# Third layer of a coupling network with stationary weights, logits on TensorE, and a new order of the second half

**Profiler page.** One profiled execution on the slowest core, in us unless ns is written; L12 is line 12 of the kernel. 1 busy time (PEld: TensorE's weight loads), 2 busy tenths in 40 slices (PEclk: granted clock), 3 DMA queues, 4 the chain that ended last, 5 costly groups with the idle time before them and its releaser, 6 DMA issues. The chain is left out here.

```text
span 851.2 us, 13841 instructions
## 1 busy us (share of the span) xinstructions
PE 783.6 (92%) x4368; PEld 619.6 (73%) x4368; DVE 581.7 (68%) x1403; ACT 502.6 (59%) x1148; POOL 418.8 (49%) x525
## 2 busy tenths in 40 slices
PE   4699999999999999999999878999999999999962
PEld 3478888888888888888888755666666766666641
DVE  3578788787877877878878733456666566655564
ACT  2366656575666565656656435556666576766643
POOL 4747635554375366454742013445555555556341
PEclk9699999999999999999999989989999899999975
DMA  7000111011001100110000062000000000001001
GB/s 202 0 2 1 50 50 45 6 51 50 27 26 50 50 26 27 50 51 25 25 2 2 1 217 81 1 25 26 25 26 25 26 26 26 26 25 51 26 25 50
DMA packets 34571, 32.45 MB, mean 38 GB/s; under 512 B 3524, under 2 KB 34244, under 8 KB 34500
## 3 DMA queue, kind: packets, MB, share of 16 engines
q1 hardware_dynamic: 34500, 31.56, 11.6%
HBM read 16.88 MB, written 14.68 MB: 37 GB/s over the span
## 5 line engine op out<-in xcount | busy, mean ns | idle before, releaser
L385 POOL TENSOR_TENSOR rope_a<-x_all,cos_sb 128x384 f32<-128x384 f32 x60 | 61.1, 1018 | 187.9 <-ACT x_all L510 185.5
L557 ACT ACTIVATE x_all<-scores_ps,neg_max 128x384 f32<-128x384 f32 (+7 forms) x128 | 95.0, 745 | 51.2 <-DVE neg_max L681 50.9
L583 DVE TENSOR_TENSOR pT_lo<-bank,pT_hi 128x512 fp32r<-128x512 f32 x192 | 102.9, 551 | 23.8 <-ACT pT_hi L510 21.8
L510 ACT ACTIVATE pT_hi<-bank 128x512 fp32r<-128x512 f32 x192 | 89.9, 492 | 42.4 <-PE bank L833 40.5
L1347 PE MATMUL cycle_ps<-h,w_sb 128*128 128x512 f32 x192 | 94.9, 631 | 10.3 <-ACT h L1118 8.3
L681 DVE TENSOR_REDUCE neg_max<-scores_ps 128x1 f32<-128x384 f32 (+7 forms) x128 | 94.4, 748 | 6.6 <-PE scores_ps L806 6.5
L833 PE MATMUL bank<-ident,x_all 128*128 128x128 f32 x576 | 85.9, 274 | 1.3 <-DVE pT_lo L583 0.7
L1168 DVE TENSOR_TENSOR x0T_lo<-made_ps,x0T_hi 128x512 fp32r<-128x512 f32 x32 | 21.9, 686 | 95.4 <-ACT x0T_hi L1083 95.4
L833 PEld LDWEIGHTS bank<-ident,x_all 128*128 128x128 f32 x576 | 67.2, 141 | 11.1 <-DVE pT_lo L583 1.2
L725 PE MATMUL scores_ps<-k_hi,q_hi 128*128 128x512 f32 (+1 forms) x192 | 73.6, 383 | 0.0
L725 PE MATMUL oT_ps<-pT_hi,v_hi 128*128 128x512 f32 x192 | 72.8, 379 | 0.0
(11 more groups left out here) (136 smaller groups left out, 2104.9 us busy)
## 6 DMA issues: line engine op xcount, KB each, us to landing
x_all<-x SPq DMA_DIRECT2D x16, 512.0 KB, 3.9
out<-x_all SPq DMA_DIRECT2D x16, 512.0 KB, 2.9
x<-x_all SPq DMA_DIRECT2D x12, 512.0 KB, 2.9
x_all<-x SPq DMA_DIRECT2D x6, 1024.0 KB, 7.1
x_all<-wqkv SPq DMA_DIRECT2D x1, 512.0 KB, 5.1
sin_sb<-sin_t SPq DMA_DIRECT2D x1, 512.0 KB, 7.0
cos_sb<-cos_t SPq DMA_DIRECT2D x1, 256.0 KB, 5.7
x<-wo SPq DMA_DIRECT2D x1, 256.0 KB, 5.4
```

What stands on the lines that cost most here:

```text
L510: return nc.scalar.activation(out, in_, ACT.Copy)
L557: nc.scalar.activation(probs[u % 2][:, k, 0:keys], scores_ps[k % 2][:, 0:keys], ACT.Exp, bias=neg_max[:, u * G + k:u * G + k + 1], accum_o ...
L583: return dve.tensor_tensor(out, whole, hi.bitcast(F32), ALU.subtract)
```

**Old kernel.**

- median of 3 runs: 848.66 us (848.32 to 855.57)
- profiled execution: its time / its span: 852.7 us / 851.2 us
- PE busy, whole span: 783.6 us (92%)
- DVE / ACT / POOL busy, whole span: 581.7 (68%) / 502.6 (59%) / 418.8 us (49%)
- 600 to 800 us: PE / DVE / ACT / POOL busy: 191.6 / 128.0 / 134.3 / 112.3 us
- granted clock, 600 to 700 / 700 to 800 us: 0.95 / 0.98
- POOL L1067, h3 times w4: 34.9 us, x48, 727 ns each
- DVE L1194, sum to the logits, 600 to 800 us: 12.3 us, x30, 410 ns each

**Task.**

```python
x = x + attention(layernorm(x))
h = layernorm(x)
gf = sigmoid(mlp3(h.mean(axis=1)))          # global net, one value per batch element
out = h
for _ in range(3):                           # three cycles
    t = gelu(out @ w1 + b1)                  # 256 -> 256
    t = gelu(t @ w2 + b2)                    # 256 -> 128
    t = gelu(t @ w3 + b3)                    # 128 -> 64
    tf = sigmoid(t @ w4 + b4)                # 64 -> 1, one logit per token
    coupling = 0.1 + adaptive_range * (0.7 * gf + 0.3 * tf - 0.5) * 2
    out = out + coupling * twist(out)        # twist permutes four blocks of 64, with signs
x = x + out
```

**Patch.** The third layer holds w3 (128 x 64) stationary and streams the tokens, 256 at a time: the first 256 tokens of a group go to partitions 0 to 63, the others to partitions 64 to 127. Its output has the features on the partitions, so b3 becomes the bias of the gelu, and the bias product goes. The logits are two matmuls with the gelu's output stationary and a block-diagonal w4 (128 x 2) moving; they land in free columns of the same PSUM tile, where the tanh reads them. GpSimd's product and VectorE's sum go. All four lists of steps of the second half are new; the attention's are not touched.

```diff
+HALVES = P // H3
-        self.w4_sb = sb("w4_sb", [P, H3])
+        self.w4_sb = sb("w4_sb", [P, HALVES])
+        self.b3_sb = sb("b3_sb", [P, 1])
...
 PERIODS = {
     "tensor": [
-        ("product", -1, 1), ("product", -1, 2), ("h2", -1, 0), ("product", -1, 3), ("h3", -1, 0),
-        ("h2", -2, 1), ("h2", -3, 2), ("h3", -2, 1), ("turn", 0, 0), ("turn", 0, 1), ("h3", -3, 2),
-        ("global", 0, 0), ("global", 0, 1), ("global", 0, 2), ("product", 0, 0), ("spread", -1, 1),
-        ("spread", -2, 2),
+        ("h2", -2, 1), ("h3", -1, 0), ("h2", -3, 2), ("h3", -2, 1), ("turn", 0, 0), ("turn", 0, 1),
+        ("h3", -3, 2), ("dot", -1, 0), ("global", 0, 0), ("dot", -2, 1), ("global", 0, 1),
+        ("dot", -3, 2), ("global", 0, 2), ("product", 0, 0), ("spread", -1, 1), ("spread", -2, 2),
+        ("product", 0, 1), ("product", 0, 2), ("product", 0, 3), ("h2", 0, 0),
     ],
     "scalar": [
-        ("gelu1", -3, 2), ("product", -1, 3), ("h3", -1, 0), ("h2", -2, 1), ("h2", -3, 2),
-        ("h3", -2, 1), ("turn", 0, 0), ("turn", 0, 1), ("h3", -3, 2), ("squash", -2, 1),
-        ("global", 0, 0), ("global", 0, 1), ("squash", -1, 0), ("global", 0, 2), ("squash", -3, 2),
-        ("final", -3, 0), ("product", 0, 0), ("product", 0, 1), ("gelu1", 0, 0), ("gelu1", -1, 1),
-        ("h2", 0, 0), ("product", 0, 2), ("final", -3, 1), ("final", -3, 2), ("final", -3, 3),
+        ("h2", -1, 0), ("final", -4, 3), ("gelu1", -3, 2), ("h2", -2, 1), ("h3", -1, 0),
+        ("product", -1, 2), ("product", -1, 3), ("h2", -3, 2), ("h3", -2, 1), ("turn", 0, 0),
+        ("turn", 0, 1), ("global", 0, 0), ("h3", -3, 2), ("squash", -2, 1), ("global", 0, 1),
+        ("squash", -1, 0), ("squash", -3, 2), ("global", 0, 2), ("final", -3, 0), ("product", 0, 0),
+        ("product", 0, 1), ("final", -3, 1), ("gelu1", 0, 0), ("gelu1", -1, 1), ("final", -3, 2),
     ],
     "vector": [
-        ("squash", -3, 2), ("mix", -1, 1), ("mix", -2, 2), ("stats", 1), ("final", -3, 0),
-        ("final", -3, 1), ("final", -3, 2), ("final", -3, 3), ("turn", 1, 0), ("dot", -1, 1),
-        ("turn", 1, 1), ("dot", 0, 0), ("squash", -1, 1), ("dot", -2, 2), ("global", 1, 2),
-        ("squash", 0, 0),
+        ("mix", -2, 1), ("mix", -3, 2), ("stats", 0), ("final", -4, 0), ("final", -4, 1),
+        ("final", -4, 2), ("final", -4, 3), ("turn", 0, 0), ("turn", 0, 1), ("squash", -2, 1),
+        ("global", 0, 2), ("squash", -1, 0), ("squash", -3, 2),
     ],
     "gpsimd": [
-        ("stats", 2), ("scale", 2), ("dot", 1, 0), ("dot", 0, 1), ("dot", -1, 2), ("affine", -1),
-        ("mix", 1, 1), ("mix", 0, 2),
+        ("scale", -1), ("affine", -4), ("mix", -2, 1), ("mix", -3, 2), ("stats", 0),
     ],
 }
...
-                        pool.tensor_tensor(h3_w4[c][:], h3[c][:],
-                                           f.w4_sb[:].unsqueeze(1).broadcast_to([P, G, H3]),
-                                           ALU.mult).then_inc(h3_w4_ready[c], 1)
...
-                        nc.scalar.activation(h3[c][:].rearrange("p t k -> p (t k)"),
-                                             cycle_ps[c][:, 0:G * H3],
-                                             ACT.Gelu).then_inc(h3_ready[c], 1)
+                        nc.scalar.activation(h3[c][:], cycle_ps[c][:, 0:G * P // HALVES],
+                                             ACT.Gelu, bias=f.b3_sb[:]).then_inc(h3_ready[c], 1)
...
-                        dve.tensor_reduce(logit[c][:], h3_w4[c][:], AX_X, ALU.add).then_inc(logit_ready[c], 1)
...
-                        nc.tensor.matmul(ps.rearrange("p (t k) -> p t k", k=H3), f.ones_r[:],
-                                         f.b3_parts[:].unsqueeze(1).broadcast_to([BIAS_ROWS, G, H3]),
-                                         start=True, stop=False)
-                        for t in range(G):
-                            mm = nc.tensor.matmul(ps[:, t * H3:(t + 1) * H3],
-                                                  h2[c][:, t * P:(t + 1) * P], f.w3_sb[:],
-                                                  start=False, stop=t == G - 1)
+                        width = G * P // HALVES
+                        for half in range(HALVES):
+                            mm = nc.tensor.matmul(cycle_ps[c][half * H3:(half + 1) * H3, 0:width],
+                                                  f.w3_sb[:], h2[c][:, half * width:(half + 1) * width],
+                                                  start=True, stop=True)
                         mm.then_inc(h3_done[c], 1)
+                    if kind == "dot":
+                        c, = rest
+                        pe.wait_ge(h3_ready[c], m + 1)
+
+                        tiles = G // HALVES
+                        logits = cycle_ps[c][:, LOGITS].rearrange("p (s t) -> p t s", t=tiles)
+                        for t in range(tiles):
+                            mm = nc.tensor.matmul(logits[:, t, :], h3[c][:, t * P:(t + 1) * P],
+                                                  f.w4_sb[:], start=True, stop=True)
+                        mm.then_inc(dot_done[c], 1)
```

More of the change, by code:

```diff
@@ L25 @@
 BLOCK = D // 4
-BIAS_ROWS = 33
+HALVES = P // H3
 SLOTS = 4
@@ L169, in __init__ @@
         self.sign = sb("sign", [P, 2])
-        self.ones = sb("ones", [BIAS_ROWS, P])
-        self.ones_r = sb("ones_r", [BIAS_ROWS, P], F32R)
         self.w1_hi = [sb(f"w1_hi{n}", [P, DC, D], F32R) for n in range(2)]
@@ L176, in __init__ @@
         self.w3_sb = sb("w3_sb", [P, H3])
-        self.w4_sb = sb("w4_sb", [P, H3])
+        self.w4_sb = sb("w4_sb", [P, HALVES])
         self.b1_sb = sb("b1_sb", [P, DC])
         self.b2_sb = sb("b2_sb", [P, 1])
-        self.b3_f = sb("b3_f", [BIAS_ROWS, H3])
-        self.b3_parts = sb("b3_parts", [BIAS_ROWS, H3], F32R)
+        self.b3_sb = sb("b3_sb", [P, 1])
         self.b4_f = sb("b4_f", [P, 1])
@@ L244, in ffn_weight_loads @@
         (f.w3_sb, w["cn_w3"]),
-        (f.w4_sb, w["cn_w4"].rearrange("k n -> n k").partition_broadcast(P)),
+        (f.w4_sb[0:H3, 0:1], w["cn_w4"]),
+        (f.w4_sb[H3:, 1:2], w["cn_w4"]),
         (f.b1_sb, w["cn_b1"].rearrange("(c p) -> p c", p=P)),
         (f.b2_sb, w["cn_b2"].rearrange("(p a) -> p a", a=1)),
-        (f.b3_f[0:1, :], w["cn_b3"].rearrange("(a n) -> a n", a=1)),
-        (f.b3_f[BIAS_ROWS - 1:, :], w["cn_b3"].rearrange("(a n) -> a n", a=1)),
+        (f.b3_sb[0:H3, :], w["cn_b3"].rearrange("(p a) -> p a", a=1)),
+        (f.b3_sb[H3:, :], w["cn_b3"].rearrange("(p a) -> p a", a=1)),
         (f.b4_f, w["cn_b4"].rearrange("(a n) -> a n", a=1).partition_broadcast(P)),
@@ L402, in _ @@
                 sp.dma_start(xt[n][:, tiles(g), :], x_view[n, :, tiles(g), :]).then_inc(x_loaded[n][g], 16)
-            sp.wait_ge(zeroed, 8)
+            sp.wait_ge(zeroed, 7)
             with nc.allow_non_contiguous_dma(reason="small vectors"):
@@ L434, in _ @@
             pool.memset(minus_half[:], -0.5).then_inc(zeroed, 1)
-            pool.memset(f.ones[:], 1.0).then_inc(zeroed, 1)
             pool.memset(f.sign[:, 0:1], -1.0).then_inc(zeroed, 1)
             pool.memset(f.sign[:, 1:2], 1.0).then_inc(zeroed, 1)
-            pool.memset(f.b3_f[:], 0.0).then_inc(zeroed, 1)
-            pool.wait_ge(zeroed, 8)
+            pool.memset(f.w4_sb[:], 0.0).then_inc(zeroed, 1)
+            pool.wait_ge(zeroed, 7)
             for m in (ident, ident_b):
@@ L596, in prepare @@
                     dve.tensor_copy(f.w1_hi[0][:], w1_f[:]).then_inc(f_prepared, 1)
-                    dve.tensor_copy(f.b3_parts[:], f.b3_f[:]).then_inc(f_prepared, 1)
-                    dve.tensor_copy(f.ones_r[:], f.ones[:]).then_inc(f_prepared, 1)
                 if part == 2:
-                    dve.wait_ge(f_prepared, 3)
+                    dve.wait_ge(f_prepared, 1)
                     dve.tensor_tensor(f.w1_lo[0][:], w1_f[:], f.w1_hi[0][:].bitcast(F32),
                                       ALU.subtract).then_inc(f_prepared, 1)
-                    last_row = f.b3_parts[BIAS_ROWS - 1:, :]
-                    dve.tensor_tensor(last_row, f.b3_f[BIAS_ROWS - 1:, :], last_row.bitcast(F32),
-                                      ALU.subtract).then_inc(f_prepared, 1)
                 if part in (3, 4):
-                    dve.wait_ge(f_prepared, 5 + (part - 3) * DC)
+                    dve.wait_ge(f_prepared, 2 + (part - 3) * DC)
                     of = (f.w1_hi, f.w1_lo)[part - 3]
@@ L616, in prepare @@
                         dve.tensor_scalar(dst[:], src[:], by, None, ALU.mult).then_inc(f_prepared, 1)
-                    dve.wait_ge(f_prepared, 13)
+                    dve.wait_ge(f_prepared, 2 + 2 * DC + 4)
             def do(b, half, parity):
@@ L947, in ffn_phase @@
         h2 = [sb(f"h2_{c}", [P, G * P]) for c in range(FFN_CYCLES)]
-        h3 = [sb(f"h3_{c}", [P, G, H3]) for c in range(FFN_CYCLES)]
-        h3_w4 = [sb(f"h3_w4_{c}", [P, G, H3]) for c in range(FFN_CYCLES)]
-        logit = [sb(f"logit{c}", [P, G]) for c in range(FFN_CYCLES)]
```

(32 more changed lines are left out.)

**After the run.** Run time went down by 3.5%.

The changed kernel takes 822.12 us (median of 4 runs, 821.78 to 823.53), the kernel before 852.12 us in the runs beside it (4 runs, 848.32 to 856.24). The ratio is 0.965, with a 95% interval of 0.9589 to 0.9711: 30 us less. The forecast was 831 us, between 820 and 843 us; from the 848.66 us that stood behind it, that is 17.7 us less. Medians are of all runs unless a text says otherwise; the ratios leave out the one slow run, over 1.5% above the fastest of its kernel, which is named where it stands.

The account below looks back on a forecast made before the run. TensorE was taken to bound the second half; -0.55 us a group, -9 us for sixteen, and -2 us at the end gave 838 us, 827 us with the halves overlapping; 831 us was taken, range 820 to 843.

Parts of the forecast that it names:

- TensorE's own order is what counts: Second half: TensorE, 96% busy between 600 and 800 us, sets the time by work and waits in one group, sixteen times.
- the last group's chain: End of the second half: GpSimd's 0.73 us and VectorE's 0.41 us go for 0.5 us, three times, -2 us.
- The third layer: TensorE, each cycle: bias and eight short products, 1.25 us, become four passes of 256 columns, 0.9 us one after the other.
- The logits on TensorE: TensorE, each cycle: four added passes with a column or two, 0.5 us.
- The waits that they cover: TensorE, each group: idle around the global net (0.7 us) or for x0T_lo (0.65 us), with the order 1.0 us covered.
- The order: TensorE, between last product and second layer: 0.53 us for a pass pitch of 0.23 us; new order takes away 0.3 us.
- The sum: TensorE, each group: 0.45 us added less 1.0 us covered, -0.55 us, -9 us for sixteen groups.
- the overlap: Third layer's two halves overlapping by a pass: 0.22 us off each, 0.7 us a group, 11 us in all.
- The fear that TensorE would now wait for x0 or for the gelu ahead of each logit: Rival, TensorE's new order: 1 us of waits a group, nothing covered, 870 us; slower by over 1% had 6%.

**Why the prediction was right: TensorE's list of each group got shorter, by work and by waits.**

The main cause: TensorE bounds the second half, and the change takes 1.95 us from its order of a group without the global net (18.52 to 16.57 us) and 1.5 us from one with it (19.79 to 18.28 us). The new operations carry most of it: in the old order they alone brought the kernel from 847.66 to 830.91 us, 16.8 us, where the new order alone brought it to 840.72 us, 6.9 us. The full change is 30 us below the kernel before in its own session (852.12 to 822.12 us), and 25.5 us below the 847.66 us of the other session. The parts' 23.7 us leave a rest that only the two together give: in a group with the global net the parts take 0.7 and 0.37 us, the whole 1.51 us, and eight times 0.4 us is about 3.5 us.

**TensorE's own order is what counts.** This held. With GpSimd's and VectorE's logit steps gone, their busy times fell by 34.1 and 16.8 us, and the last group's chain by 3.2 us (2 us were forecast); the other 26.5 us came period by period, in fifteen periods of TensorE.

**The third layer.** The forecast gave 0.9 us for four passes of 256 columns one after the other, instead of 1.25 us, and 0.22 us less if the halves, which write different partitions, overlapped by a pass. It took 0.58 us. This is the term that was most mis-sized: three layers give 3 x 0.67 = 2.0 us a group, less 0.1 us that the second layers next to them take longer, where the forecast had 1.05 to 1.7 us. The side-by-side running was real, and yet it was worth little. With 128 stationary columns (w3 beside zeros), which the halves cannot share, the layer took 0.87 us, but a group only 0.3 us more than with the halves side by side, and the kernel 827.04 us for 822.12. So of the 1.9 us that the third layers give a group, some 1.6 us come from doing away with the bias product and the eight short passes (0.12 us each, for 64 columns, where 256 columns take 0.22 us), and 0.3 us from the halves running together. The 0.29 us that each layer seems to gain by start times is given back for two thirds by what stands next to it: a second layer of four passes between two third layers takes 1.91 us instead of 1.71, the transposes 1.02 instead of 0.87. I had expected 15 us from that term in the experiment and measured 4.9; the step that failed there was to take the distance between two starts as the cost of the first.

The side-by-side running can be seen directly. In the timeline of PE from 706.15 to 706.25 us, the changed kernel's first two passes of a third layer, of 0.38 us each, end 0.44 us after the first one's start, so the second started about 0.06 us after the first:

```profile
706.20 0.44 PE L1326 MATMUL cycle_ps<-h,w_sb 128*64 128x256 f32 x2
```

In the timeline of PEld, the four weight loads of this layer:

```profile
706.20 0.20 PEld L1326 LDWEIGHTS cycle_ps<-h,w_sb 128*64 128x64 f32 x4 [0.76 <-issue]
```

and, with 128 stationary columns, the first load and the other three of the layer whose matmuls start at 729.80 us:

```profile
729.38 0.19 PEld L1328 LDWEIGHTS cycle_ps<-h,w_sb 128*128 128x128 f32 x1 [0.24 <-issue]
729.80 0.62 PEld L1328 LDWEIGHTS cycle_ps<-h,w_sb 128*128 128x128 f32 x3 [0.24 <-issue]
```

A load of 64 columns lasts 0.13 us (median of 112), so four in 0.20 us overlap one another. But the first of them starts at the same moment as its layer's first matmul, 706.20 us, where with 128 columns the first load starts 0.42 us ahead of the matmul (729.38 and 729.80 us). The time given back stands at these places, where the width of the stationary operand changes, ahead of a third layer and behind it; why the load does not run ahead there, no run shows.

The Trainium skill's page "TensorE: Matmul & The Clock Gate", in "Part 3: Packing small matmuls — row/col tiling", says that matmuls whose outputs lie in different 32-partition column groups run concurrently, and gives 2.38 times the speed for three tiles of 32 columns. The trace agrees that it happens with two halves of 64 columns in fp32, at 0.58 for 0.87 us by start times, 1.5 times the speed; its gain over the whole group, 0.3 of 16.9 us, is a third of what these start times suggest.

**The logits on TensorE.** The forecast was 0.5 us each. Three take 1.36 us in a group without the global net, 0.45 us each, and 1.51 us in one with it. Right within 10%.

**The waits that they cover.** The forecast was 1.0 us a group, the new order's 0.3 us included. In a group without the global net 0.81 us passed between the end of the third layer and the first product, for x0T_lo (the second part of x0), and with the first product and the spreads 0.23 us more went; with the old operations the wait for x0T_lo stayed at 0.65 us whatever the order. In a group with the global net the forecast estimated 0.7 us of idle time, and it was two waits of 0.35 us, both gone after the change. With the 0.4 us of the new order, 1.4 us were covered in a group without the global net and 1.1 us in one with it, a little more than forecast. That the logits' place matters is shown by the kernel with the logits moved behind the global net: it had 1.04 us of waits (0.34, 0.35 and 0.35 us), 0.96 us more a group, and took 830.29 us. The 0.34 us among them is a wait that only the shorter third layer uncovers.

**The order.** It puts all of the products between the first gelu's input and the second layer, and the gap of 0.53 us ahead of the second layer is gone: 0.3 us a group were forecast, 0.37 to 0.38 us measured with the new order alone.

**The sum.** It is 1.73 us a group on average, where the forecast had 0.55 us, or 1.25 us with the overlap, and took about the middle. The direction and the mechanism held. The size did not quite: third layers and covered waits both gave more than forecast, nothing cancelled, and 30 us were gained for a forecast of 17.7. The time still fell within the range, near its lower end, and the kernel before took 3.5 us more beside it (852.12 us) than when the forecast was made (848.66 us), which is a part of the 30. The fear that TensorE would now wait for x0 or for the gelu ahead of each logit didn't come true: in the changed kernel TensorE is busy 16.57 of 16.57 us in a group without the global net and 18.22 of 18.28 us in one with it.

What stays open is why TensorE's clock falls in some groups with the global net and not in others. It costs 1.6 us each time, sometimes 2.9 to 3.1 us. In the one profiled execution of each kernel it came in one of six such groups with the old operations in the new order, in four of six before and after the change, in five with 128 stationary columns, and in all six both with the new operations in the old order and with the logits behind the global net. The count is the same before and after, and the stretches at the full clock show the gain by themselves, so the clock does not explain it.

**What to carry to other kernels.**

Where an in-order engine bounds the kernel, look for its waits on a chain of small steps (here the gelus of the global net, and the split of x0 into two parts) and put work of its own that is ready into them: in a group without the global net 1.36 us of logit products lengthened TensorE's order by only 0.3 us, since about 1 us of waits went; in one with it, 1.51 us of them by 0.8 us. Hold the small operand stationary and stream the long one: four passes of 256 columns replace nine short ones, and the bias moves into the activation. That gelu now takes 0.47 us instead of 0.38 us on ScalarE, which does not show in TensorE's order here. Judge a stretch by the period, not by the distance to the next start, since its neighbours may pay for it.

**What the runs showed of the hardware that was not expected.**

- Two fp32 matmuls with 64 stationary columns each, into partitions 0 to 63 and 64 to 127 of one PSUM tile, take 0.58 us by starts where two with 128 columns take 0.87 us, and their four weight loads, of 0.13 us each, are done in 0.20 us. The neighbours of such a layer, ahead and behind, together take 0.10 to 0.20 us longer by starts, so that a group gains 0.3 us for three layers.
- At the full clock an fp32 pass of 256 moving columns behind a load of 128 columns takes 0.22 us, one of 64 columns 0.12 us, and one of two columns 0.11 us: between 2 and 64 columns the pitch hardly follows the columns.
- In groups with the global net, whose products have one column each, the clock fell to 1.2 GHz for a stretch behind them. In the kernel with the logits behind the global net this is to be seen in the timeline of PE (granted clock 0.50 from 665.0 to 667.5 us):

```profile
665.36 0.63 PE L1265 MATMUL made_ps<-x0T_lo,w_hi 128*128 128x512 f32 x1
665.78 0.63 PE L1266 MATMUL made_ps<-x0T_hi,w_lo 128*128 128x512 f32 x1
```

The starts lie 0.42 us apart, where the same passes lie 0.23 us apart at the full clock. Ahead of it, TensorE had idled 1.04 us in three pieces among the global net's products. Idle time is not needed for it: in the changed kernel the clock fell in the same place in four of six such groups, in one of them with TensorE busy 19.86 of 19.92 us.
